# Two attention-and-expert blocks on one core: VectorE's steps cut into pieces, softmax normalised with tokens on the partitions, two-block exponentials in three slots in the causal layer, first chunk first

## The edit

1. The steps Q, R, S, Y2, Y3 and the routing G are generators that stop at marks; each piece is a step of its own in `ORDER`. The simulation keeps, for VectorE and for GpSimd, a time until which the last placed piece is taken to last, and holds back a step while that is over 5 units ahead.
2. The statistics of a chunk of layer 0 wait in the list for the normalisation of the chunk before.
3. Softmax division: the unnormalised output is transposed first (D), so that tokens are on the partitions; the reciprocal is of 32 or 64 sums per partition instead of 512 columns; the result goes to `AO`, is transposed back (E) and projected (W). The evicted run's buffer comes free with D instead of W, and there are two of them instead of three.
4. In the causal layer an exponential covers two blocks instead of three, PSUM holds three slots of two banks instead of two of three, scores run three ticks ahead instead of two, and the ring of results has 16 places instead of 15.
5. The normalisation N of the causal layer is done by ScalarE, with scale and shift per token.
6. Of each part's stores, those of the data are issued ahead of those of the constants.

```diff
-EXPB = 3
-RING = 15
+EXPB = (3, 3, 2)
+SLOTS = (2, 2, 3)
+RINGS = (15, 15, 16)
-OSLOTS = 3
+OSLOTS = 2
...
+PARTS = {"Q": 4, "R": 5, "Y2": 6, "Y3": 4, "S": 3}
+ROUTE_PARTS = (5, 11)
+def spread_of(step):
+    kind = step[0]
+    dve = {"N": 7, "P1": 4, "P2": 4, "P3": 4, "P4": 4, "F": 5, "D": 6, "E": 4, "W": 4, "Q": 5, "R": 5, "Y2": 5, "Y3": 5,
+           "L": 2, "G": 5, "B": 4, "T": 4, "Y1": 4}
+    pool = {"S": 11 if step[1] < 2 else 22, "VG": 7}
...
         if a == 0:
-            add(("Q", a, c))
+            add(("Q", a, c, 0), *([(("N", pa, pc), 0)] if prev else []))
         elif a != 2:
-            add(("Q", a, c), (("R", a - 1, c), 24))
+            add(("Q", a, c, 0), (("R", a - 1, c, 4), 12))
...
-            if ready(after) and not (on_pe and bank[0] > now):
+            late = any(length and t > now + 5 for length, t in zip(apart, free))
+            if not late and ready(after) and not (on_pe and bank[0] > now):
...
+                if kind == "N" and step[1] == 2:        # ScalarE
+                    for q in range(CT):
+                        t = c * CT + q
+                        last = act.activation(XN[:, q, :], X[:, t, :], ACT.Identity,
+                                              bias=SHIFT[:, t:t + 1], scale=RSTD[0][:, t:t + 1])
...
                     g0, g1 = PHASES[p]
+                    ahead = SLOTS[2 * p]
                     if g0 <= t < g1:
                         pe.wait_ge(exped, t + 1)
-                    if g0 <= t + 2 < g1:
-                        scores(t + 2)
+                    if g0 <= t + ahead < g1:
+                        scores(t + ahead)
...
                 if kind == "D":                         # TensorE
-                    pe.matmul(PS[:, BG, :], SEL[TB.runs[r][0]][:, :], OSB[r % OSLOTS][:, :],
-                              start=True, stop=True).then_inc(filled, 1)
+                    transposes(lambda k: OSB[r % OSLOTS][:, k * P:(k + 1) * P]).then_inc(filled, 1)
+                if kind == "E":
+                    for k in range(CT):
+                        last = pe.transpose(PS[0:M, BG, k * P:(k + 1) * P], AO[:, k, 0:M], w["ident"][:, :])
...
                 if kind == "D":                         # VectorE
-                    v.reciprocal(RCP[:, :], PS[:, BG, :]).then_inc(emptied, 1)
-                    v.wait_ge(emptied, BANK[step])
-                    v.tensor_tensor(o, o, RCP[:, :], ALU.mult).then_inc(normal, 1)
+                    step_done(v.reciprocal(RC[:, :, 0:n], res[:, :, :, L.hd]))
+                    v.tensor_tensor(dst, res[:, :, :, 0:L.hd],
+                                    RC[:, :, 0:n].unsqueeze(3).broadcast_to([P, CT, n, L.hd]), ALU.mult)\
+                     .then_inc(normal, 1)
+                if kind == "E":
+                    v.tensor_copy(AT[0:M, :], PS[0:M, BG, :]).then_inc(emptied, 1)
...
+            def go_on(key, work, final):
+                work = running.pop(key, work)
+                rest = next(work, "ended")
```

More of the change, by code:

```diff
@@ L89, in __init__ @@
     def __init__(self):
-        self.units, self.runs, self.blocks = [], [], []
-        self.loads, self.load_of, self.values = [], {}, []
-        self.first_exp, self.end_exp = [], []
+        self.units, self.runs, self.exps = [], [], []
+        self.loads, self.load_of = [], {}
+        self.first_exp, self.end_exp, self.at, self.exp_of = [], [], [], []
+        at = 0
         for a, L in enumerate(LAYERS):
-            while len(self.blocks) % EXPB:
-                self.blocks.append(None)
-            self.first_exp.append(len(self.blocks) // EXPB)
+            if a == 2:
+                at = 0
+            self.first_exp.append(len(self.exps))
+            blocks = []
             for b in range(BATCHES):
@@ L101, in __init__ @@
                         for pieces in L.run_units(half, range(g * L.pair, (g + 1) * L.pair)):
-                            u = len(self.units)
-                            self.units.append((a, b, half, pieces, len(self.runs), len(self.blocks)))
-                            self.blocks += [(u, h) for h in range(QH)]
+                            blocks += [(len(self.units), h) for h in range(QH)]
+                            self.units.append((a, b, half, pieces, len(self.runs)))
                         self.runs.append((a, b, half, g, start, len(self.units)))
[L106 to L109, removed]
+            for k in range(0, len(blocks), EXPB[a]):
+                for n, (u, h) in enumerate(blocks[k:k + EXPB[a]]):
+                    if h == 0:
+                        self.at.append((at + k + n) % RINGS[a])
+                    if h == QH - 1:
+                        self.exp_of.append(len(self.exps))
+                self.exps.append((a, at + k, blocks[k:k + EXPB[a]]))
+            at += -(-len(blocks) // EXPB[a]) * EXPB[a]
+            self.end_exp.append(len(self.exps))
+        where = {blk: e for e, (a, at, blocks) in enumerate(self.exps) for blk in blocks}
+        for u, (a, b, half, pieces, run) in enumerate(self.units):
             for j, *_ in pieces:
@@ L118, in __init__ @@
         self.value_end = {}
-        for u, (a, b, half, pieces, run, at) in enumerate(self.units):
+        for u, (a, b, half, pieces, run) in enumerate(self.units):
             for j, *_ in pieces:
@@ L135, in products_at, with units_before @@
             return []
-        return [self.blocks[k][0] for k in self.exp_blocks(t - LAGS[p]) if self.blocks[k][1] == QH - 1]
+        return [u for u, h in self.exps[t - LAGS[p]][2] if h == QH - 1]
+    def units_before(self, e):
+        a, at, blocks = self.exps[e]
+        final = at + len(blocks) - 1 - RINGS[a]
+        while e >= 0:
+            if self.exps[e][0] == 2 != a or self.exps[e][0] != 2 == a:
+                return 0
+            if self.exps[e][1] <= final:
+                blocks = self.exps[e][2]
+                return blocks[min(final - self.exps[e][1], len(blocks) - 1)][0] + 1
+            e -= 1
+        return 0
 TB = Tables()
@@ L161, in order, with parts @@
     before = {k: CHAINS[n - 1] for n, k in enumerate(CHAINS) if n}
+    def parts(kind, a, c):
+        for k in range(1, PARTS[kind]):
+            add((kind, a, c, k), ((kind, a, c, k - 1), 0))
     def chain(a, c):
@@ L184, in order @@
         chain(a, c)
-    for n, (key, first, final, at) in enumerate(TB.loads):
+    for n, (key, first, final, u) in enumerate(TB.loads):
         a, b, half, j = key
-        after = [(("S", a, 2 * b), 8), (("S", a, 2 * b + 1), 8)]
+        after = [(("S", a, 2 * b, 2), 8), (("S", a, 2 * b + 1, 2), 8)]
         if n >= KQSLOTS:
@@ L203, in order @@
         if r == RUNS_BY[a, c][-1]:
-            add(("W", a, c), *[(("D", q), 22) for q in RUNS_BY[a, c]])
+            add(("E", a, c), (("D", r), 8))
+            add(("W", a, c), (("E", a, c), 6))
             if a != 1:
-                add(("R", a, c), (("W", a, c), 6))
+                add(("R", a, c, 0), (("W", a, c), 6))
+                parts("R", a, c)
     for m in range(2):
@@ L243, in background @@
                 if on_pe:
-                    bank[0] = now + HOLD.get(step[0], 8)
+                    bank[0] = now + 8
+                for k, length in enumerate(apart):
+                    free[k] = max(free[k], now) + length
             else:
@@ L282, in order @@
                 after = [(("W", 1, c) if m == 0 else ("P1", 3, c), 8), (("T", m, c), 6)]
+            if i >= 2 * NT[m] and i % NT[m] == 0:
+                after.append((("Y0", m, i // NT[m] - 2), 0))
             until(after)
@@ L297 @@
 for step_ in ORDER:
-    _n[step_[0]] = _n.get(step_[0], 0) + 1
-    COUNT[step_] = _n[step_[0]]
+    name_ = (step_[0], step_[3]) if step_[0] in PARTS or step_[0] == "G" else step_[0]
+    _n[name_] = _n.get(name_, 0) + 1
+    COUNT[step_] = _n[name_]
     if step_[0] in PE_STEPS:
         BANK[step_] = len(BANK) + 1
-CHAIN_NO = {k: n for n, k in enumerate(CHAINS)}
+_e = [s[1:] for s in ORDER if s[0] == "E"]
+FORMER = {k: _e[n - 1] if n else (None, None) for n, k in enumerate(_e)}
 assert [s[1:] for s in ORDER if s[0] == "N"] == CHAINS
-assert [s[1:] for s in ORDER if s[0] == "S"] == [k for k in CHAINS if k[0] < 3]
+assert [s[1:3] for s in ORDER if s[0] == "S" and s[3] == 0] == [k for k in CHAINS if k[0] < 3]
 def build_program(nc, t_in, out):
@@ L345, in build_program @@
         RSTD = [sb(f"RSTD{k}", [P, TILES]) for k in range(2)]
-        TMP = [sb(f"TMP{k}", [P, CT]) for k in range(4)]
+        TMP = [sb(f"TMP{k}", [P, CT]) for k in range(8)]
+        SHIFT = sb("SHIFT", [P, TILES])
         MX = sb("MX", [P, CT, QH])
@@ L440, in new_quads, with slot @@
         def new_quads(e):
-            return [n for n, (key, first, final, at) in enumerate(TB.loads) if first == e]
+            return [n for n, (key, first, final, u) in enumerate(TB.loads) if first == e]
+        def slot(e):
+            a = TB.exps[e][0]
+            return EXPB[a] * (e % SLOTS[a])
         NEW = [new_quads(e) for e in range(TB.end_exp[-1])]
```

(74 more changed lines are left out.)

272 lines of the change are left out of this document (154 added, 118 removed).

## What the kernel has to compute

```python
# x: (4, 1024, 128) float32
x = x + ln(attention0(ln(x)))      # 16 heads of 4, all keys, left 64 channels
x = x + ln(ffn0(ln(x)))            # 16 heads of 4, all keys, then 8 experts, top 2, gelu
x = x + ln(attention1(ln(x)))      # 16 heads of 8, causal
x = x + ln(ffn1(ln(x)))            # 16 experts, 4 groups, top 4, silu gate, shared expert
# attention: softmax(q k^T * scale) v, then an output projection
# experts:   combine weights from a softmax or sigmoid, every expert computed, weighted sum
```

## Where the time went without the edit

| what | before |
|---|---|
| median of 3 runs | 2289.6 us (2287.96 to 2291.15) |
| profiled execution: its time, its span | 2289.11 us, 2287.3 us |
| busy: PE, ACT, DVE, POOL | 1981.2, 1441.1, 905.6, 539.9 us |
| mean granted TensorE clock | 0.973 |

### Profiler output for the unedited kernel

One profiled execution on the slowest core, in us unless ns is written; L12 is line 12 of the kernel. 1 busy time (PEld: TensorE's weight loads), 2 busy tenths in 40 slices (PEclk: granted clock), 3 DMA queues, 4 the chain that ended last, 5 costly groups with the idle time before them and its releaser, 6 DMA issues.

```text
span 2287.3 us, 30073 instructions
## 1 busy us (share of the span) xinstructions
PE 1981.2 (87%) x11132; PEld 666.4 (29%) x11132; DVE 905.6 (40%) x2748; ACT 1441.1 (63%) x1275; POOL 539.9 (24%) x616
## 2 busy tenths in 40 slices
PE   1789999898988888888989979877878999999998
PEld 0222222122212111123434422222223444444443
DVE  5133333222212020216676654747456432333333
ACT  0799999999999999983333368756762122222221
POOL 0311112111100000000132335332313334443333
PEclk9999999999999999999999989988999999999999
DMA  3312222111111011100122223121400000000000
GB/s 112 91 43 54 64 66 61 45 48 47 48 29 29 25 27 29 29 8 0 37 83 69 74 94 117 62 84 43 168 4 1 5 3 3 5 5 5 5 5 5
DMA packets 84934, 98.91 MB, mean 43 GB/s; under 512 B 8832, under 2 KB 67712, under 8 KB 84096
## 3 DMA queue, kind: packets, MB, share of 16 engines
q1 hardware_dynamic: 84736, 96.26, 14.4%
HBM read 60.58 MB, written 35.65 MB: 42 GB/s over the span
## 4 chain that ended last, share of the span: by engine, by line
PE 51%; ACT 19%; issue 13%; DVE 13%; POOL 1%; DMA 1%; SPq 1%; ACTq 0%; DVEq 0%; POOLq 0%
ACT PR L618 18%; PE PS L770 11%; PE PS L806 10%; PE PS L789 7%; PE PS L790 7%; PE PS L752 6%; PE PS L784 4%; PE PS L850 2%; PE PS L691 1%; DVE ST L943 1%; DVE RCP L1141 1%; PE PS L889 1%; DVE PR L1206 1%; PE PS L876 1%; DVE YN L950 1%
## 5 line engine op out<-in xcount | busy, mean ns | idle before, releaser
L618 ACT ACTIVATE PR<-PS 128x1536 f32<-128x1536 f32 x876 | 1193.5, 1522 | 136.6 <-PE PS L752 131.7
L770 PE MATMUL PS<-PR,VG 128*32 128x512 f32 (+3 forms) x5632 | 712.0, 584 | 26.1 <-POOL PR L578 16.9
L752 PE MATMUL PS<-QG,KG 32*128 32x512 bf16 (+4 forms) x2816 | 392.3, 376 | 127.3 <-ACT PR L618 105.9
L673 ACT ACTIVATE PR<-PS 128x512 f32<-128x512 f32 x200 | 119.3, 597 | 431.7 <-PE PS L790 431.6
L806 PE MATMUL PS<-PR,MW 128*128 128x512 f32 x656 | 342.7, 605 | 26.9 <-DVE PR L1206 26.9
L752 PEld LDWEIGHTS PS<-QG,KG 32*128 32x128 bf16 (+1 forms) x2816 | 99.4, 92 | 701.0 <-ACT PR L618 543.2
L606 POOL TENSOR_TENSOR PR<-PR,WT 128x512 f32<-128x512 f32 x176 | 222.5, 1267 | 329.2 <-DVE PR L1208 329.2
L1208 DVE TENSOR_TENSOR PR<-PR,PS 128x512 f32<-128x512 f32 x200 | 136.4, 687 | 342.0 <-ACT PR L673 341.9
L789 PE MATMUL PS<-MT,MW 128*128 128x512 f32 x400 | 209.6, 606 | 27.3 <-DVE PR L1208 26.2
L790 PE MATMUL PS<-MT,MW 128*128 128x512 f32 x400 | 208.3, 603 | 0.0
L997 DVE COPY OSB<-PS 128x512 f32<-128x512 f32 x32 | 22.1, 692 | 453.0 <-PE PS L770 453.0
(11 more groups left out here) (135 smaller groups left out, 1168.6 us busy)
## 6 DMA issues: line engine op xcount, KB each, us to landing
KG<-k_rows SPq DMA_DIRECT2D x64, 256.0 KB, 3.2
KG<-k_rows SPq DMA_DIRECT2D x32, 512.0 KB, 3.8
QG<-q_rows SPq DMA_DIRECT2D x64, 128.0 KB, 3.4
QG<-q_rows SPq DMA_DIRECT2D x32, 256.0 KB, 4.4
q_rows<-PT SPq DMA_DIRECT2D x16, 192.0 KB, 2.8
k_rows<-PT SPq DMA_DIRECT2D x16, 192.0 KB, 2.8
q_rows<-PT SPq DMA_DIRECT2D x24, 128.0 KB, 2.6
k_rows<-PT SPq DMA_DIRECT2D x24, 128.0 KB, 2.4
```

The source lines that it names most:

```text
L618: act.activation(PR[:, at:at + n, :], PS[:, bank:bank + n, :], ACT.Exp, scale=LAYERS[a].scale).then_inc(exped, 1)
L673: act.activation(h, PS[:, 2 * (i % 2), :], ACT.Silu).then_inc(act_done[1], 1)
L752: last = pe.matmul(PS[:, bank, col:col + CHUNK - off], KG[k][r0:r0 + rows, h // L.hps, kt * P:(kt + 1) * P], QG[k][r0:r0 + rows, h // L.hp ...
L770: last = pe.matmul(PS[32 * h:32 * h + 32, ACC, off:CHUNK], VG[:, v, kt, h, :], PR[:, (at + h) % RING, col:col + CHUNK - off], start=(u == ...
```

## Timing with the edit

Run time went down by 5.5%.

The changed kernel takes 2163.5 us (2161.35 to 2164.27, 4 runs) against 2288.9 us before; the ratio is 0.9449, 95% interval 0.9433 to 0.9466, so 125 us or 5.5% less. The profiled execution took 2163.5 us with a span of 2160.8 us.

The account below looks back on a forecast made before the run. Bounds: a start without overlap, ScalarE's exponentials in two attention layers, nobody full in the causal layer, TensorE in two expert stages; 18 + 5 + 18 + 18 + 40 = 99 us less, so 2190 us, 8 in 10 between 2145 and 2240.

Parts of the forecast that it names:

- Expert stage 1: Expert stage 1: shorter pieces of VectorE's routing and normalisation give back 18 us of TensorE's 26.2 us of waits.
- Expert stage 0: Expert stage 0: shorter pieces of VectorE's routing and normalisation give back 18 us of TensorE's 26.9 us of waits.
- Causal layer: Causal layer: fewer TensorE waits, against more ScalarE work, with three slots; 350 us instead of 390, so 40 less.
- a normalisation stuck behind reciprocals: Causal layer: TensorE's 30.7 us wait goes nearly whole, since ScalarE normalises and the reciprocal shrinks.
- Three slots: Causal layer: with three slots, ScalarE needing 305 us and TensorE about 320, the layer was expected at 350 us.
- the 295 forecast: Causal layer: 288 two-block exponentials at an estimated 1.02 us keep ScalarE busy 295 us instead of 270.
- The prediction's other side: Causal layer: ScalarE's 0.53 us idle per exponential may belong to each handover; layer grows about 85, kernel 2325 us; slower 0.06.
- Start: Start: first normalisation no longer waits for all eight chunks' statistics; first transpose moves up 21 us, 18 counted.
- Layers 0 and 1: First two layers: reciprocals of 3.4 us leave VectorE, which is not the bound; ScalarE idles only 36 us; 5 us.

## Review

### Why the prediction's time was right and some of its terms were not

The time fell by 125 us, from 2288.9 to 2163.5; 2190 was forecast, with a range of 2145 to 2240. **The main cause of the gain is the list: VectorE's steps are cut into pieces, and pieces are held apart.** With the pieces put together again and nearly all else kept, the kernel took 2267.1 us, 104 more; with nothing held apart, 2381.4 us. Of the other parts three were undone one at a time and gave nothing: three-block exponentials 2164.0, a long reciprocal in every division with room for it in the list 2165.3, no precedence of the first chunk 2158.8 us. ScalarE's normalisation, the transposed division itself and the order of the stores were not undone. Neither the 104 us nor the 218 are shares of the 125, as both runs are slower than the kernel before in some stage (expert stage 0 took 326 us in both, 298 before). Shown stage by stage are the start and expert stage 1; in the causal layer only a part is.

That the sum came so near has some luck in it: expert stage 0 gave 15 us less than forecast, while expert stage 1 and the causal layer gave 39 more, in part by causes for which the sum had no term.

- **Expert stage 1, 18 us forecast, 38.7 measured: right mechanism, term too small.** The forecast took two thirds of TensorE's 26.2 us of waits behind unbroken routing and normalisation. They went almost wholly (0.6 left), and 13 us more came from TensorE's busy time, which fell from 534.6 to 521.4 us for nearly the same products, at a granted clock of 1.00 instead of 0.98. The forecast had no term for that. In the kernel before, the window from 1760 to 1780 has a clock of 0.75, and this is what it looks like there; a pair of products takes 1.02 us, then, after a wait of 8 us behind the routing, 2.07:

```profile
1760.00:1780.00 20.00, 12.03 (x22) 4.96 (x21) 13.34 (x57) 2.39 (x4) 5.43 (x5) 0.75 0.00 0
```

```profile
1765.38 1.02 PE L806 MATMUL PS<-PR,MW 128*128 128x512 f32 x2
1774.37 2.07 PE L789 MATMUL PS<-MT,MW 128*128 128x512 f32 x2 [7.97 <-DVE PR L1208]
1776.24 1.91 PE L790 MATMUL PS<-MT,MW 128*128 128x512 f32 x2
```

  That is about the ratio of 2.4 to 1.2 GHz, the clock's two levels: time is lost again behind the wait. The Trainium skill, page "TensorE: Matmul & The Clock Gate", Part 1, states that the array's clock goes down to the lower level when the engine idles and comes back with work; the trace agrees for this wait. Not every wait was paid twice: of seven waits of 2.3 us in this stage, four had pairs of 1.6 to 2.1 us behind them, and three had pairs of 1.0 to 1.1. With the pieces together, 26.6 us of waits and the clock of 0.98 came back.

- **Expert stage 0, 18 us forecast, 3.4 measured: the step failed.** "Shorter pieces between them should give back 18 in each" holds only if the pieces collide with nothing else. Here the new list put four 128x128 normalisations on VectorE into the 9 us in which GpSimd splits a causal chunk: 6.56 us or more instead of 1.11, six times, so that TensorE still waited 25.0 us for VectorE. With that one piece placed behind the split (and the causal layer's first tick held until the stage's last output copy) the wait went, the stage took 268.7 us instead of 294.2 and the kernel 2143.0. The price could have been read before: a normalisation that overlaps GpSimd's work was already stretched there, 2.65 us for four at 1744 us. The Trainium skill, page "SBUF — State Buffer", section "Who interferes with whom", states that VectorE's two-port modes (which `tensor_scalar` can enter) and GpSimd exclude each other for whole instructions; the trace agrees, with VectorE's four ending at 1089.09 us and GpSimd's last at 1089.02.

- **Causal layer, 40 us forecast, 58.0 measured: right sign, partly wrong reasons.** That TensorE's 30.7 us of waits at the transposes go was right; what they stood behind was misread. The prediction saw a normalisation stuck behind reciprocals. In the kernel before, one of the three waits ran from 1485.5 to 1495.7 us (VectorE's rows, then TensorE's):

```profile
1490.92 0.20 DVE L1054 RECIPROCAL T<-T 128x8 f32<-128x8 f32 x1
1491.15 1.11 DVE L950 TENSOR_SCALAR XN<-X,MEAN,RSTD 128x128 f32<-128x128 f32 x4
1492.18 3.35 DVE L1141 RECIPROCAL RCP<-PS 128x512 f32<-128x512 f32 x1
```

```profile
1495.68 1.09 PE L691 MATMUL PS<-ident,XN 128*128 128x128 f32 x4 [10.16 <-DVE RCP L1141]
```

  VectorE was at its unbroken routing from 1477.5 to 1491.1; only then came the normalisation, and after it the reciprocal that empties the PSUM bank which the transposes need. So over half of the wait was routing. With nothing held apart in the list, three waits of 10.1 us came back, for a copy behind 12 us of routing, although the reciprocal was short and ScalarE normalised. With routing unbroken but the steps held apart they did not. So the shorter reciprocal and ScalarE's normalisation, to which the prediction gave the credit, do not remove them by themselves: it takes the spacing.

  The reciprocal's length is a small part at most: 3.35 us added to every division left the layer at 344 us, 7 more, once the list had room for it. Three slots, counted as a help, are not it either: with three blocks in two slots the layer took 331 us. Unbroken statistics, normalisation and routing made it 379 us, by a way that the forecast left out: GpSimd stands in its line with the residual addition until VectorE's normalisation ends, and the masks behind it are late (TensorE waited 48.6 us for them, 16.1 in the changed kernel). The cost of two-block exponentials was overestimated: 271.0 us of busy time instead of the 295 forecast, as the forecast added up the lengths of records that overlap (192 of 1455 ns are 279 us, and the row has 269.8). The prediction's other side, that ScalarE's idle time of 0.53 us per exponential belongs to each handover and would grow with their number, did not come true: 30.8 us before 288 exponentials are 0.11 each. (Its 2325 us also took 50 us for a start and two expert stages that the forecast has at 54.)

  TensorE's rows also show that the new division needs less of it: selection product and projection took 17.4 and 14.4 us in this layer, the two transposes and the projection now take 9.8, 4.6 and 8.1. That and a clock of 0.95 instead of 0.92 are part of its 33 us less of busy time. Whether ScalarE's normalisation carries a part was not tried alone, nor were pieces alone in the kernel before; how the 58 us divide among the list, the transposed division and ScalarE's normalisation stays open.

- **Start, 18 us forecast, 25.8 measured: right mechanism, row misread.** The forecast took the 25 us up to 43.12, in which VectorE computed statistics, for those of all eight chunks. They were the last six; the first two were done from 3.9 to 12.2 us, and VectorE then waited for loads until 18.05. So the first normalisation moved by 35 us, to 7.9. The first exponential moved by less: the second chunk's statistics now waited 4.2 us for a load, and one of the first stores took 7.55 us instead of 2.06, while the loads of the experts' weights, two of about 1 MB each, were under way or just landed. Chain that ended last, after:

```profile
24.11 7.55 DMA k_rows<-PT
...
38.02 2.06 DMA k_rows<-PT
40.09 0.35 SPq L557
40.48 3.48 DMA QG<-q_rows
```

  Either the precedence of the first chunk or the spacing is enough for this: without spacing, precedence alone brought 25 us (69.4 to 44.5); with spacing, taking it away changed the first exponential by 1.2 us.

- **Layers 0 and 1, 5 us forecast, 0.6 measured.** ScalarE is the bound there, as was said, and VectorE's 54 us of reciprocals that went were worth next to nothing.

### What to carry to other kernels

Where five engines walk in order through one list, look at what each instruction stands behind, not at busy time: 107 us of extra VectorE work, a long reciprocal in each softmax division, cost 2 us with room for it in the list and 115 without. Cut long steps of a shared engine and keep the pieces apart, but check what each new place overlaps with, here GpSimd above all; one misplaced piece hid nearly the whole gain of a stage (3.4 us instead of 29). Count a removed TensorE wait with the slow clock that can follow it: in one stage 26 us of waits were worth 39.

### What the runs showed of the hardware

- Four TENSOR_SCALAR of 128x128 float32 on VectorE took 6.56 us instead of 1.11 while GpSimd cast and subtracted 128x1024; a TENSOR_TENSOR of 128x512 just before took 1.53 us instead of 0.69.
- Exponentials of 1024 columns cost ScalarE no more in all than those of 1536: 271.0 us for 288 against 269.8 for 192. Each record of the smaller ones is 1054 ns long, but busy time per instruction is 0.94 us, so that neighbours overlap a little.
- A reciprocal of 128x512 float32 on VectorE takes 3352 ns also when its source is in SBUF; from PSUM it took 3354 in the causal layer before.
